# An attention and expert kernel: another order in the first block, the last block and the expert stage, and spread tokens for the score matmuls

### What is the reference?

```
h = layernorm(x)
q, k, v = h Wq' + bq, h Wk' + bk, h Wv' + bv       # heads split and moved as below
Q, K, V = each reshaped to (n, s, 16, 32) -> (n, 16, s, 32)
scores  = einsum('nqhd,nkhd->nhqk', Q, K) / sqrt(32)
attn    = softmax(scores); o = einsum('nhql,nlhd->nqhd', attn, V)
x       = x + reshape(o) Wo' + bo
z       = layernorm(x); gate = softmax(z Wg); top 2 of 8, weights top / (sum(top) + 1e-9)
out     = x + sum over the 2 chosen experts of weight * (z We[expert])
```

### What was edited?

The first block: the stores of the spare rows go out before the v part of block 0 is stored; the wait for them moves from the first `shift` to the second normalisation of block 0. The last block has an order of its own on every engine: both halves of the scores first, the routing of block 14 right behind, its logits and counts in the banks of `pr`, and one piece of `diag` copied by VectorE. The expert stage runs in the same block of the program, with no end of block between; its PSUM tiles lie over those of the mixing stage. Rows of the next tiles are loaded once a tile's fields have been read (`row_of` keeps the row numbers) and not once its scatter-add has landed. The `w_lo` conversions are spread over VectorE and GpSimd, some behind the first tiles' splits. There is one tile less (135). In every block the scores of 4 column groups c, issued one after the other, read the tokens c * 8 + t and not t * 4 + c, and ScalarE writes q and k in the order that this needs, q in four pieces and not two.

The diff, cut to its core; blank space is left out of account in the expert stage, which moves to the left:

```diff
-E_TILES = TOK * TOPK // P + NE
+E_TILES = TOK * TOPK // P + NE - 1
...
+        self.ex_tp = ps_lent("ex_tp", [P, EU, C, P])     # lies over sc and pv
+        self.sc = ps("sc", [P, PAIRS, W])
+        self.pv = ps("pv", [P, OCT, NC, W])
+        self.ex_fo = ps_lent("ex_fo", [P, EU, BANK])     # lies over pr and gp
+        self.pr = ps("pr", [P, 2, BANK])
+        self.gp = ps("gp", [P, 2, BANK])
...
+    def gate_banks(r):
+        if isinstance(r, int) and r >= NB - 2:
+            return pr[:, 0, 0:P], pr[:, 1, 0:RK]
+        return flat[:, 0:P], flat[:, BANK:BANK + RK]
...
 sync, iteration(b):
             load(p, 1)
+            if b == -1:
+                store_spares()
...
         iteration(-1)
-        sp.wait_ge(spare0_set, 2)
-        sp.dma_start(out[TOK:TOK + P, :], mem.spare0[:, 0:E]).then_inc(spare0_out, 16)
-        for i in range(SPARE_TILES):
-            sp.dma_start(xs[NE * CAP + i * P:NE * CAP + (i + 1) * P, :], mem.spare0[:, :]).then_inc(spare0_out, 16)
...
         sp.wait_ge(listed, 16 * TPB * TOPK * NB)
+        sp.wait_ge(tb, T_STEPS)
...
 scalar, evacuate(p, o):
             if o < C:
-                to = to.rearrange("p (a g o c) -> p g a o c", a=NA, g=NG, c=NC)
-                frm = frm.rearrange("p (a o g c) -> p g a o c", a=NA, g=NG, c=NC)
-                for g in range(NG):
-                    ins = nc.scalar.activation(to[:, g], frm[:, g], ACT.Identity, bias=bias[:, o:o + 1])
+                to = to.rearrange("p (a g u c t) -> p g u a c t", a=NA, g=NG, u=NU, c=NC)
+                frm = frm.rearrange("p (a u t g c) -> p g u a c t", a=NA, g=NG, u=NU, c=NC)
+                for g, u in ((0, 0), (0, 1), (1, 0), (1, 1)):
+                    ins = nc.scalar.activation(to[:, g, u], frm[:, g, u], ACT.Identity, bias=bias[:, o:o + 1])
             elif o < 2 * C:
                 ins = nc.scalar.activation(
-                    to.rearrange("p (o c g) -> p o c g", c=NC, g=NG),
-                    frm.rearrange("p (o g c) -> p o c g", c=NC, g=NG), ACT.Identity, bias=bias[:, o:o + 1])
+                    to.rearrange("p (x c m) -> p x c m", x=NA * NU, c=NC),
+                    frm.rearrange("p (x m c) -> p x c m", x=NA * NU, c=NC), ACT.Identity, bias=bias[:, o:o + 1])
...
+        def final_iteration(b, r):
+            root2(r)
+            exponentials(b, 0)
+            keep_chunk(r, 0)
...
+            for c in range(NC - 1):
+                put(b, 0, c)
+            exponentials(b, 1)
+            gate_exponentials(r)
+            upper_a(b, 0)
+            put(b, 1, 0)
+            put(b, 1, 1)
+            upper_expert(0)
+            upper_a(b, 1)
+            upper_expert(1)
+            upper_expert(2)
...
 gpsimd:
                 dispatch(b - 1)
+            if known(b) and b == NB:
+                for e in range(NE - POOLS, NE):
+                    pool.wait_ge(we_hi, e + 1)
+                    pool.tensor_tensor(
+                        mem.w_lo[:, e], mem.w_raw[:, e], mem.w_hi[:, e].bitcast(F32), ALU.subtract).then_inc(we_lo_pool, 1)
...
 vector, shift(b, u):
-            if known(b) and b == 0 and u == 0:
-                dve.wait_ge(spare0_out, 16 * (1 + SPARE_TILES))
-            else:
+            if not (known(b) and b == 0 and u == 0):
                 dve.wait_ge(wtsT_done, b * NU + u)
...
 vector, apply2(r):
-            if not (known(r) and r == 0):
+            if known(r) and r == 0:
+                dve.wait_ge(spare0_out, 16 * (1 + SPARE_TILES))
+                dve.memset(xn2[:, :, X_EXPERT + TOPK:XW], 0.0).then_inc(xn2_set, 1)
+            else:
                 dve.wait_ge(listed, r * (16 * TPB * TOPK))
...
+        def final_iteration(b, r):
...
+            variances2(r)
+            maxima(b, 0)
+            shift(b, 0)
+            apply2(r)
+            sums(b, 0)
+            transpose_v(b, 0)
+            transpose_weights(b, 0)
+            maxima(b, 1)
+            shift(b, 1)
+            score_experts(r)
+            sums(b, 1)
+            choose(r)
+            lower_a(b, 0)
+            transpose_weights(b, 1)
+            on = slice((NC - 2) * W, (NC - 1) * W)
+            dve.wait_ge(wtsT_done, NB * NU)
+            dve.tensor_copy(diag[on, :, NC - 2, :], wtsT[on]).then_inc(diag_dve, 1)
+            transpose_v(b, 1)
+            find_places(r)
...
         def last_iteration(r):
...
             apply2(r)
+            lower_expert(0)
             dve.memset(mem.spare[:, :], 0.0).then_inc(spare_set, 1)
-            lower_expert(2)
...
+            lower_expert(1)
             score_experts(r)
             choose(r)
-            lower_expert(3)
             find_places(r)
...
             make_tables()
-            for e in range(4, NE):
+            dve.wait_ge(tb, T_STEPS)
+            for e in range(2, NE - POOLS - 2):
                 lower_expert(e)
...
 tensor, scores(b, u, first, last):
-                    tok = u * (NC * OCT) + t * NC + c
+                    token = u * (NC * OCT) + c * OCT + t
...
 tensor, iteration(b, ...):
+            if known(b) and b == NB - 1:
+                scores(b, 0, 0, OCT)
+                scores(b, 1, 0, OCT)
+                for c in range(C):
+                    transpose2(r, c)
+                    if c % 2 == 1:
+                        logits(b, r, c - 1)
+                        logits(b, r, c)
+                times_v(b, 0)
+                count_chosen(r)
+                project_out(b, 0)
+                times_v(b, 1)
+                project_out(b, 1)
+                return
...
 experts_stage, sync, tile:
-                        sp.wait_ge(added[r % U], s * (16 * UE // U) + 16 * (r // U + 1))
+                sp.wait_ge(both_done, s * (2 * UE) + 2 * r + 2)
                         carry_wait(sp, carried)
                         load_x(s + 1, r)
...
 gpsimd, tile:
-                        out, bass.IndirectOffsetOnAxis(xin[:, r, X_ROW:X_ROW + 1].bitcast(U32), 0), yout[:, r % U, :], None,
+                out, bass.IndirectOffsetOnAxis(row_of[:, r:r + 1].bitcast(U32), 0), yout[:, r % U, :], None,
                         compute_op=ALU.add).then_inc(added[r % U], 16)
...
 vector, split:
+            dve.tensor_copy(row_of[:, r:r + 1], xin[:, r, X_ROW:X_ROW + 1]).then_inc(both_done, 1)
...
 vector:
                     split(0, r)
+        for e in range(4, NE - mixed["POOLS"]):
+            lower_weight(e)
+        for e in range(mixed["POOLS"]):
+            dve.wait_ge(mixed["we_lo_pool"], e + 1)
+            dve.sem_inc(mixed["we_lo"], 1)
                 tiles(dve, tile)
...
 tensor, tile:
+            if first:
+                pe.wait_ge(mixed["we_lo"], e + 1)
```

More of the change, by code:

```diff
@@ L157, in lent, with ps, ps_lent @@
             return tile
+        def ps(name, shape):
+            return kept.enter_context(nc.psum_tensor(f"p_{name}", shape, F32))
+        def ps_lent(name, shape):
+            with nc.psum_tensor(f"p_{name}", shape, F32) as tile:
+                pass
+            return tile
+        self.ex_tp = ps_lent("ex_tp", [P, EU, C, P])
[4 more added lines that the diff above has]
+        self.gp = ps("gp", [P, 2, BANK])
         TABLE = [P, E_TILES]
@@ L203, in __init__ @@
         self.x2 = sb("x2", [P, NU, 2, E])
+        self.spare0 = lent("spare0", [P, XW])
         self.xn2 = sb("xn2", [P, TPB, XW])
@@ L224, in __init__, with mixing_stage @@
         self.weight = sb("weight", [P, EU])
-def mixing_stage(nc, block, sem, ps, sb, mem, x, wqkvT, bqkv, woT, bo, wg, we, identity, consts, late, qkv, xs, out):
+def mixing_stage(nc, block, sem, sb, mem, x, wqkvT, bqkv, woT, bo, wg, we, identity, consts, late, qkv, xs, out):
     OUTS = 3 * C
@@ L232, in mixing_stage @@
     A_STEPS = 3
+    T_STEPS = 20
+    POOLS = 2
     w_split, xT, xin, outs, kdi, diag = mem.w_split, mem.xT, mem.xin, mem.outs, mem.kdi, mem.diag
@@ L286, in mixing_stage @@
     spare0_out = sem("spare0_out")
+    xn2_set = sem("xn2_set")
     consts_set = sem("consts_set")
@@ L332, in mixing_stage @@
     we_lo = sem("we_lo")
+    we_lo_pool = sem("we_lo_pool")
+    diag_dve = sem("diag_dve")
     tb = sem("tb")
@@ L393, in load_expert, with store_spares @@
             sp.dma_start(mem.w_raw[:, e], we[e].rearrange("(c p) m -> p c m", p=P)).then_inc(we_in[e], 16)
+        def store_spares():
+            sp.wait_ge(spare0_set, 2)
+            sp.dma_start(out[TOK:TOK + P, :], mem.spare0[:, 0:E]).then_inc(spare0_out, 16)
+            for i in range(SPARE_TILES):
+                sp.dma_start(xs[NE * CAP + i * P:NE * CAP + (i + 1) * P, :], mem.spare0[:, :]).then_inc(spare0_out, 16)
         def iteration(b):
@@ L521, in put @@
             op = nc.scalar.copy(diag[on, :, c, :], wtsT[on])
-            if c == NC - 2:
+            if c == (1 if known(b) and b == NB - 1 and u == 1 else NC - 2):
                 op.then_inc(diag_act, 1)
@@ L548, in iteration @@
             r, p = b - 1, b + 1
+            if known(b) and b == NB - 1:
+                final_iteration(b, r)
+                return
             if projects:
```

(177 more changed lines are left out.)

141 lines of the change are left out of this document (10 added, 131 removed).

### Where does the old version spend its time?

The page is one execution under the profiler, slowest core; times in us unless marked ns, Lnnn a source line. Parts: engine busy times, 40 slices in busy tenths (PEclk is TensorE's granted clock), DMA queues, the critical chain, the costliest instruction groups (busy, mean ns, idle before and its releaser), DMA issues. The chain is left out here.

```text
span 1556.5 us, 31110 instructions
## 1 busy us (share of the span) xinstructions
PE 1420.7 (91%) x10496; PEld 1149.2 (74%) x10497; DVE 905.1 (58%) x2059; ACT 554.7 (36%) x838; POOL 477.0 (31%) x335
## 2 busy tenths in 40 slices
PE   6789999999999999999999998518899999999995
PEld 5568888888888888888888887416677877877874
DVE  5257576586586686676676765774344444444442
ACT  3244354354363453453554543521111111111110
POOL 2020322322322322322322322322444444434443
PEclk9989999999999999999999999858999999999998
DMA  6755756757657657666666667735788888879785
GB/s 228 191 148 171 199 165 221 203 163 232 191 164 233 190 169 228 194 177 213 192 187 210 183 178 225 251 141 114 134 146 157 155 152 157 149 137 163 142 161 83
DMA packets 206744, 276.12 MB, mean 177 GB/s; under 512 B 15024, under 2 KB 113712, under 8 KB 204080
## 3 DMA queue, kind: packets, MB, share of 16 engines
q1 hardware_dynamic: 176816, 204.94, 45.9%
q0 software_dynamic: 29824, 69.75, 23.1%
HBM read 133.27 MB, written 141.36 MB: 176 GB/s over the span
## 5 line engine op out<-in xcount | busy, mean ns | idle before, releaser
L1047 PE MATMUL p_pr<-s_xT,s_w_split 128*128 128x512 f32 x2304 | 557.7, 398 | 17.4 <-ACT s_outs L497 14.4
L1047 PEld LDWEIGHTS p_pr<-s_xT,s_w_split 128*128 128x128 f32 x2304 | 429.8, 190 | 115.2 <-ACT s_outs L497 14.8
L1340 PE MATMUL s_fo<-s_w_hi,s_ex_xT 128*128 x1088 | 381.4, 413 | 4.6 <-issue 4.6
L1275 POOL DMA_INDIRECT out<-s_ex_y,s_ex_x x136 | 211.7, 1556 | 297.1 <-issue 178.0
L1340 PEld LDWEIGHTS s_fo<-s_w_hi,s_ex_xT 128*128 128x128 f32 x1088 | 209.9, 193 | 51.7 <-issue 8.5
L1287 ACT CAST s_ex_xT<-s_tp 128x512 fp32r<-128x512 f32 x136 | 79.8, 587 | 417.3 <-PE s_tp L1325 417.3
L634 POOL TENSOR_TENSOR s_wts<-s_wts,s_total 128x1024 f32<-128x1024 f32 x32 | 76.8, 2399 | 467.1 <-DVE s_total L728 467.1
L1340 PE MATMUL s_fo<-s_w_lo,s_ex_xT 128*128 x544 | 217.1, 399 | 0.0
L1309 DVE TENSOR_SCALAR s_ex_y<-s_fo,s_weight 128x512 f32<-128x512 f32 x136 | 102.1, 751 | 183.4 <-PE s_fo L1340 183.4
L657 POOL DMA_INDIRECT xs_scratch<-s_xn,s_slot x128 | 128.0, 1000 | 216.1 <-DVE s_slot L855 173.9
L1094 PE MATMUL p_gp<-s_wo,s_a_split 128*128 128x512 f32 x768 | 179.6, 390 | 4.4 <-DVE s_a_split L751 4.4
(11 more groups left out here) (121 smaller groups left out, 1348.7 us busy)
## 6 DMA issues: line engine op xcount, KB each, us to landing
s_ex_x<-xs_scratch SPq DMA_DIRECT2D x136, 260.0 KB, 3.3
s_xin<-x SPq DMA_DIRECT2D x16, 1024.0 KB, 5.1
q_scratch<-s_outs SPq DMA_DIRECT2D x64, 256.0 KB, 3.0
s_q<-q_scratch SPq DMA_DIRECT2D x64, 256.0 KB, 4.8
k_scratch<-s_outs SPq DMA_DIRECT2D x64, 256.0 KB, 2.9
s_kdi<-k_scratch SPq DMA_DIRECT2D x64, 256.0 KB
v_scratch<-s_outs SPq DMA_DIRECT2D x64, 256.0 KB, 3.3
s_x<-x SPq DMA_DIRECT2D x64, 256.0 KB
```

Of the source, the lines that this page charges most:

```text
L1047: mm = pe.matmul(pr[:, o % 2, :], w_split[:, sp_, w, c, f:f + P], xT[:, mp, c, :], start=(n == 0), stop=(n == 3 * C - 1))
L1275: pool.indirect_dma_start(out, bass.IndirectOffsetOnAxis(xin[:, r, X_ROW:X_ROW + 1].bitcast(U32), 0), yout[:, r % U, :], None, compute_op= ...
L1340: mm = pe.matmul(fo[:, r % U, :], xT[:, r % U, s_, c, :], w.rearrange("p e m -> p (e m)"), start=(k == 0), stop=(k == 3 * C - 1))
```

### How fast was the old version?

| what | value |
|---|---|
| measured, median of 3 (lowest to highest) | 1562.7 us (1562.63 to 1565.04) |
| the profiled execution: time, span, granted clock | 1558.32 us, 1556.5 us, 0.964 |
| TensorE busy | 1420.7 us, 91% |
| VectorE, ScalarE, GpSimd busy | 905.1 (58%), 554.7 (36%), 477.0 us (31%) |
| four `w_lo` conversions on VectorE after the tables | 8.89 us, from 1042.43 us |
| first transposes of expert rows, first and last expert matmuls | from 1055.16 us; 1059.72 us, to about 1539 us |
| last scatter-adds in the chain that ended last | 4.67 us from 1532.85, 5.08 from 1538.56, 4.61 from 1544.68 |

### What was expected?

The prediction took TensorE as busy all the time between about 120 and 980 us, with most other gains from its idle time elsewhere. Terms 8 + 11 + 9 + 7 + 35 + 6 = 76 us, from 1562.7 to 1487 us, range 1466 to 1508.

### What happened to the run time?

Change in run time: -6.0%.

The changed kernel took 1467.4 us (median of 4 runs, 1465.03 to 1470.11), the kernel before 1562.66 us beside it: a ratio of 0.9397, 95% interval 0.9363 to 0.9431. That is 95 us less. Its profiled execution took 1465.03 us with a span of 1463.0 us, 93.5 us shorter than the span before. TensorE was busy for 1379.3 us (94%), at a granted clock of 0.975.

The account below looks back on a forecast made before the run.

Parts of the forecast that it names:

- the last block: Last block: routing block 14 earlier removes the 9.3 us that the normalisation waits for its scatter; counted 9 us.
- the expert stage: Expert stage: row loads no longer wait for their buffer's scatter-add; 135 tiles at 3.22 us, 35 of 44 us counted.
- The spread tokens: Score matmuls: reading tokens eight apart narrows their gap to value matmuls; at most 29 us, 8 us counted.
- The start: Start: the spare-store waits (VectorE 17.0, TensorE 14.4 us) move to the second normalisation, v's stores queue behind; 11 us counted.
- Ahead of the experts: Before the experts: a `w_lo` conversion, four after the tables (8.89 us) and the block's end leave the path; 7 us.
- The end: Very end of the kernel: one serialised spare tile less saves 6 us.
- The strongest way to the other side: Score matmuls: spread reads collide and take twice 44.5 ns, losing 91 us, ending at 1586 us; chance of slower 0.02.

### Why was the prediction right in direction and range, and what was mis-sized?

The prediction said 1487 us in a range of 1466 to 1508; the kernel took 1467.4 us. It named the right mechanisms for most of the gain, but three terms were too small, two were too large, and one step failed. The measured time is near the lower end of the range, and partly by luck: had the 9 us counted for the last block come as well, it would have been below 1466 us.

**Main cause: the expert stage, 44.7 of the 93.5 us of the span (35 forecast).** The step said that freeing the row load from the scatter-add of its buffer takes away TensorE's idle time and the loss of clock behind it. From the first to the last expert matmul the stage went from 479.3 to 434.6 us. With the wait for the scatter-add put back alone, it took 492.7 us and the kernel 1518.29 us, 51 us more. What followed: at the first tile of a new expert the scatter-adds go one behind the other, about 5 us each; a row load that waits for one of them adds its own time (5.14 us in one such place); TensorE runs out of rows, and the matmuls behind the gap run at the lower clock (0.52 granted in that place, 12 matmuls in 5.28 us and not 2.84). Of the 44.7 us, 25 are idle time of TensorE that went (26.4 us before, 1.2 after), about 3 are the tile that is no longer there, and the other 16, by difference, are matmuls that took less time as the granted clock rose. The mechanism was right, and the term was mis-sized: only 35 of the computed 44 us were counted, but nothing of them stayed behind. 135 tiles at the undisturbed 3.22 us are 434.7 us, and that is what was measured, with a clock of 1.00 (it was 0.97 over the whole stage before). The DMA share stayed at 0.84, and TensorE waited for no load, so no cost of the earlier loads shows. The 51 us are what the wait costs in the changed kernel; they do not split the 44.7 us, as with the wait put back the stage is slower than it was before.

**The spread tokens, about 24 us (8 forecast).** The step put a bound of 29 us on closing the gap between a score matmul (44.5 ns) and a value matmul (30.5 ns), and counted 8 because each matmul's own stride stays; no row gave the 8, it was a guess between 0 and 29. Measured: 35.3 ns. A block became 1.51 us shorter, 24 us for 16 blocks. With q and k in the old order the period of a block was 59.49 us and not 57.98, and the kernel took 1488.36 us, 21 us more than the changed one; with q alone in the old order 58.94 us and 1483.23 us. So the distance between what the four column groups read side by side matters, for the weight loads (q, from 4 to 32 bytes) and for the moving operand (k, from 8 to 64 bytes). How the memory makes this so was not shown. The Trainium skill, "SBUF — State Buffer", section "Door 1: The DMA port swizzle", says that consecutive accesses to the same line of 16 bytes run at full bandwidth, with two or more hits in a line, and that each access that crosses to a new line pays a penalty. Applied to each matmul by itself, that rule would leave the pace as it was, as the strides within a matmul are the same in both kernels; the trace has 2.62 us against 2.12 for 64 matmuls, and the measurement decides.

**The start, 19.2 us up to block 2 (11 forecast).** The 17.0 us wait of VectorE for the spare rows' stores, and TensorE's 14.4 us behind it, went as forecast. With the stores and the wait put back the kernel took 1478.13 us against 1466.66, 11.5 us more. The forecast that v would be late was right too: VectorE waits 8.6 us for v, TensorE 4.1. What was missed are 5.4 us before the first scores. ScalarE's and TensorE's rows of the timeline before:

```profile
40.38 0.30 ACT L478 ACTIVATE s_ln_std<-s_ln_mv,s_eps 128x4 f32<-128x4 f32 x1 [5.02 <-DVE s_ln_mv L686]
...
41.30 5.02 PE L1047 MATMUL p_pr<-s_xT,s_w_split 128*128 128x512 f32 x14 [3.08 <-ACT s_outs L499]
```

ScalarE's square root of block 1 stood ahead of k's second eviction and waited 5.02 us for its input, and TensorE waited 3.08 us for that eviction. The change also moves this root behind the k evictions (the shortened diff leaves it out), and that wait is gone. This was read from the two traces and not tried alone, and it accounts for 3.1 of the 5.4 us; where the rest comes from stays open. Another 3 us of the 19.2 are the score matmuls of two blocks.

**The last block, 1.6 us (9 forecast): the step that failed.** It said that routing block 14 earlier takes away the 9.3 us that the normalisation of block 15 waited for block 14's scatter. The slots were indeed ready 6.6 us earlier (28.8 us after block 15's first scores began, 35.4 before: 951.87 against 997.42 us). But from there to the landing of the last rows it took 25.2 us and not 20.1. The new loss is in the last scatter instruction: before, it landed 2.7 us after its start, now 8.8 us, as the second pair of expert weights was being loaded by then (issued from 962.40 us on; the DMA engines moved 367 GB/s); before, that pair was issued as the scatter began. The prediction did not ask what the DMA engines do at the new place. The standstill between the first two instructions is not new. GpSimd's rows before:

```profile
997.70 1.02 POOL L657 DMA_INDIRECT xs_scratch<-s_xn,s_slot  x1 [7.85 <-DVE s_slot L855]
1007.11 0.98 POOL L657 DMA_INDIRECT xs_scratch<-s_xn,s_slot  x1 [8.39 <-issue]
```

It was 8.39 us before and 6.64 after. With four of the weights held back until the scatter had landed, the wait was gone, the last instruction landed in 5.6 us (still not 2.7), the standstill was 3.59 us, and the kernel took 1462.35 us. The prediction also took TensorE to be busy all the time up to about 980 us; in the trace before it already stood for 3.17 and 6.93 us between 964 and 979 us, in this last block.

**Ahead of the experts, 5.1 us (7 forecast).** From the normalisation to the first expert matmul it took 37.1 us and not 42.2. The four conversions after the tables (8.89 us) no longer held the loads, which began 5.5 us behind the tables and not 9.8. What SyncE waits for there now is 2.8 us for the landing of block 15's scatter and 0.3 us for that of the spare tiles' stores; before, these two waits (3.0 and 0.3 us) were followed by one of 4.1 us for the end of the block, which the conversions held up. Of the 5.1 us, 2.0 were won up to the first of these stores, and 4.3 from there to the loads, and 1.2 were given back behind the loads. None of these was tried alone. VectorE's and GpSimd's rows of the timeline after:

```profile
1000.04 8.79 DVE L973 TENSOR_TENSOR s_w_lo<-s_w_raw,s_w_hi 128x2048 fp32r<-128x2048 f32 x2
...
1010.12 3.11 DVE L1393 SCALAR_TENSOR_TENSOR s_both<-s_ex_x,s_tile_ef 128x2 f32<-128x2 f32 x1 [1.29 <-ACT s_ex_xT L1385]
...
1016.46 4.48 DVE L1405 TENSOR_TENSOR s_w_lo<-s_w_raw,s_w_hi 128x2048 fp32r<-128x2048 f32 x2
...
1000.63 12.58 POOL L719 TENSOR_TENSOR s_w_lo<-s_w_raw,s_w_hi 128x2048 fp32r<-128x2048 f32 x2
```

Two conversions on VectorE take 8.79 us while GpSimd converts two others, and 4.48 us once it is done. A 128x2 operation of 0.22 us takes 3.11 us and ends at 1013.23 us, where GpSimd's last conversion ends at 1013.21; the first expert matmul waited for what stood behind it. The Trainium skill, "SBUF — State Buffer", section "Who interferes with whom", says that a VectorE instruction with two inputs in SBUF contends with a GpSimd instruction that reads SBUF. The trace agrees: 4.4 us against 2.24 us for one conversion.

**The end, 3.2 us (6 forecast).** After the last matmul 14.3 us remain and not 17.4; one serialised scatter-add of a spare tile is gone. The 6 us were right for tile and tail together, but the tile's 3.2 us had been counted in the expert stage already: a double count.

The sum of the terms is 5.4 + 13.8 + 19.7 + 1.6 + 5.1 + 44.7 + 3.2 = 93.5 us of span. The strongest way to the other side, that spread tokens collide, did not come true.

### What carries over to other kernels?

A buffer's reload should wait for the last reader of that buffer and not for the end of the chain behind it. A small copy of what later steps still need (here the row numbers) can cut the tie, and a wait that shows little as idle time may cost more: here 21.9 us stood before the transposes, and the stage gained 44.7 us (about 3 of them for the tile less, and about 16 by the clock). Where several small matmuls run side by side, look at how far apart they read and not only at the stride within each: compare the time of each with that of others of the same shape. And when work is moved earlier, look at what the DMA engines do at its new place.

### What was not expected of the hardware?

- Side-by-side score matmuls of the same shape and stride took 2.62 us for 64 with the four groups' reads of q 4 bytes and of k 8 bytes apart, 2.12 us with 32 and 64 bytes, and 2.39 us with q near and k far.
- GpSimd's first indirect DMA of the last block was followed by a standstill of 8.39 us before and 6.64 us after the change, and of 3.59 us with fewer loads, where 0.30 us are usual. In all three traces the second one began 1.8 us behind the landing of the first, though the kernel's code has no wait between the two. Why this happens only there stays open.
- With the load wait put back, the expert stage was slower than in the kernel before (3.65 against 3.52 us a tile). The first scatter-add began 8.3 us behind the first expert matmul there and not 5.6, as it waited for VectorE, which had two conversions (4.48 us) ahead of the first weighting. What makes up the rest was not tried, and that trace is of the slowest of four executions.
